# Cross attentions of two layers computed head by head instead of through folded weights

## The diff under test

Layers 1 and 2 no longer call `fold_context` and `cross_attention` (layer 3 still does). A single stage, `heads_attention`, makes block-diagonal keys and values from the context, and for each tile computes the queries (float32, bias added by ScalarE when they leave PSUM), the scores as one float32 product for each span of heads in a bank on top of a float32r row for the mask, the exponentials, and the product of their transposes with narrow values of 16 + 1 columns for each head. The column of ones gives the sums; VectorE divides the 256 output columns as they leave PSUM. They are turned, and multiplied with the gated output weights. The bias of the output is a float32r row again. The diff, cut to its core:

```diff
+def heads_attention(nc, g, dram, layer):
+
+    BK = B * NKEY
+    dh = D // NH
+    scale = dh ** -0.5
+    OWN = P // dh
+    GROUPS = NH // OWN
+    COLS = OWN * NKEY
+    PAD = P
+    WIDE = 3
+    V = dh + 1
+    SUM = dh
+    VALUE_FILLS = B * HKC // 2
+    K_BANK, V_BANK, VALUE_RING = 0, 1, (2, 3)
+    SC, SCBUF, PT, XQ, MIX, OUT = 0, 4, 4, 5, 6, 7
+    PT_FILLS = ((0, 4), (4, 4), (8, 2))
+    RANGES = (((0, 0, 6),), ((0, 6, 8), (1, 8, 12)), ((1, 12, 16),))
+    ps = g.ps
...
+        own, own_keys = st.sb("own", [P, OWN]), st.sb("own_keys", [P, HKC, WIDE])
+        ones, mask_w = st.sb("ones", [33, P], F32R), st.sb("mask_w", [33, B, HPB, NKEY], F32R)
+        bo_w, zero_w = st.sb("bo_w", [33, B, D], F32R), st.sb("zero_w", [33, NH * V], F32R)
+        keys = st.sb("keys", [P, GROUPS, B, COLS])
+        values = st.sb("values", [P, GROUPS, B, PAD + COLS + PAD])
+        values_w = st.sb("values_w", [P, B, HKC, WIDE, V])
+        xT, qT = st.sb("xT", [P, 2, DC, P]), st.sb("qT", [P, 2, GROUPS, P])
+        probs, probsT = st.sb("probs", [P, 2, NH, NKEY]), st.sb("probsT", [P, 2, HKC, P])
+        row_max, one_over = st.sb("row_max", [P, NH]), st.sb("one_over", [P, NH])
+        mixed, mixedT = st.sb("mixed", [P, NH, dh]), st.sb("mixedT", [P, GROUPS, P])
...
+            def turn_x(n):
+                pe.wait_ge(xn_ready, n + 1)
+                if n:
+                    pe.wait_ge(q_ready, n)
+                for c in range(DC):
+                    last = nc.tensor.transpose(ps[:, XQ, c * P:(c + 1) * P], xn[:, n, c * P:(c + 1) * P], g.ident[:])
+                last.then_inc(x_turned, 1)
+
+            def queries(n):
+                pe.wait_ge(xT_ready, n + 1)
+                for gi in range(GROUPS):
+                    for c in range(DC):
+                        last = nc.tensor.matmul(ps[:, XQ, D + gi * P:D + (gi + 1) * P], wq[:, c, gi * P:(gi + 1) * P], xT[:, n % 2, c, :],
+                                                start=(c == 0), stop=(c == DC - 1))
+                last.then_inc(q_psum_ready, 1)
+
+            def scores(n, j):
+                fill = 3 * n + j
+                if j == 0:
+                    pe.wait_ge(q_ready, n + 1)
+                if fill >= SCBUF:
+                    pe.wait_ge(centred, fill - SCBUF + 1)
+                heads, out = score_bank(n, j)
+                width = heads.stop - heads.start
+                nc.tensor.matmul(out, ones[:], mask_w[:, n // TB, 0:width, :].rearrange("p h k -> p (h k)"), start=True, stop=False)
+                for gi, first, end in RANGES[j]:
+                    last = nc.tensor.matmul(out[:, (first - heads.start) * NKEY:(end - heads.start) * NKEY], qT[:, n % 2, gi, :],
+                                            keys[:, gi, n // TB, (first - gi * OWN) * NKEY:(end - gi * OWN) * NKEY],
+                                            start=False, stop=((gi, first, end) == RANGES[j][-1]))
+                last.then_inc(scored, 1)
+
+            def turn_probs(n, k):
+                first, chunks = PT_FILLS[k]
+                if k == 0:
+                    pe.wait_ge(exp_done, n + 1)
+                if 3 * n + k:
+                    pe.wait_ge(pT_ready, 3 * n + k)
+                flat_probs = probs[:, n % 2].rearrange("p h k -> p (h k)")
+                for i in range(chunks):
+                    c = first + i
+                    w = P if c < HKC - 1 else HK_LAST
+                    last = nc.tensor.transpose(ps[0:w, PT, i * P:(i + 1) * P], flat_probs[:, c * P:c * P + w], g.ident[:])
+                last.then_inc(pT_psum_ready, 1)
+
+            def attend(n):
+                pe.wait_ge(pT_ready, 3 * n + 3)
+                if n:
+                    pe.wait_ge(mixed_ready, n)
+                nc.tensor.matmul(ps[:, MIX, 0:NH * V], ones[:], zero_w[:], start=True, stop=False)
+                for c in range(HKC):
+                    w = P if c < HKC - 1 else HK_LAST
+                    first, heads = own_window(c)
+                    last = nc.tensor.matmul(ps[:, MIX, first * V:(first + heads) * V], probsT[0:w, n % 2, c, :],
+                                            values_w[0:w, n // TB, c, 0:heads, :].rearrange("p h v -> p (h v)"),
+                                            start=False, stop=(c == HKC - 1))
+                last.then_inc(attended, 1)
+
+            def turn_mixed(n):
+                pe.wait_ge(mixed_ready, n + 1)
+                if n:
+                    pe.wait_ge(tile_done, n)
+                flat_mixed = mixed[:].rearrange("p h d -> p (h d)")
+                for gi in range(GROUPS):
+                    last = nc.tensor.transpose(ps[:, OUT, gi * P:(gi + 1) * P], flat_mixed[:, gi * P:(gi + 1) * P], g.ident[:])
+                last.then_inc(mixedT_psum_ready, 1)
+
+            def project(n):
+                pe.wait_ge(mixedT_ready, n + 1)
+                if n == 0:
+                    pe.wait_ge(wo_ready, B)
+                for gi in range(GROUPS):
+                    nc.tensor.matmul(ps[:, OUT, D:2 * D], mixedT[:, gi, :], wo_gated[:, n // TB, gi, :], start=(gi == 0), stop=False)
+                nc.tensor.matmul(ps[:, OUT, D:2 * D], ones[:], bo_w[:, n // TB, :], start=False, stop=True).then_inc(y_ready, 1)
...
+            for f in range(VALUE_FILLS):
+                b, c0 = f // (HKC // 2), 2 * (f % (HKC // 2))
+                if f >= len(VALUE_RING):
+                    pe.wait_ge(value_emptied, f - len(VALUE_RING) + 1)
+                out = ps[:, VALUE_RING[f % len(VALUE_RING)], :]
+                for c in (c0, c0 + 1):
+                    w = P if c < HKC - 1 else HK_LAST
+                    for gi in range(GROUPS):
+                        if gi * COLS < c * P + w and (gi + 1) * COLS > c * P:
+                            at = PAD + c * P - gi * COLS
+                            last = nc.tensor.matmul(out[0:w, (c - c0) * D + gi * P:(c - c0) * D + (gi + 1) * P], values[:, gi, b, at:at + w],
+                                                    g.ident[:], start=True, stop=True)
+                last.then_inc(value_filled, 1)
+            pe.wait_ge(k_ready, GROUPS)
+            pe.wait_ge(constants, 6)
+            pe.wait_ge(value_emptied, VALUE_FILLS)
+            for j in range(3):
+                scores(0, j)
+            for n in range(TILES):
+                if n + 1 < TILES:
+                    scores(n + 1, 0)
+                if n + 2 < TILES:
+                    turn_x(n + 2)
+                turn_probs(n, 0)
+                if n:
+                    turn_mixed(n - 1)
+                if n + 1 < TILES:
+                    scores(n + 1, 1)
+                turn_probs(n, 1)
+                if n + 1 < TILES:
+                    scores(n + 1, 2)
+                turn_probs(n, 2)
+                if n:
+                    project(n - 1)
+                if n + 2 < TILES:
+                    queries(n + 2)
+                attend(n)
+            turn_mixed(TILES - 1)
+            project(TILES - 1)
...
+            def turned_x(n):
+                act.wait_ge(x_turned, n + 1)
+                nc.scalar.activation(xT[:, n % 2].rearrange("p c n -> p (c n)"), ps[:, XQ, 0:D], ACT.Copy).then_inc(xT_ready, 1)
+
+            def queries(n):
+                act.wait_ge(q_psum_ready, n + 1)
+                for gi in range(GROUPS):
+                    last = nc.scalar.activation(qT[:, n % 2, gi, :], ps[:, XQ, D + gi * P:D + (gi + 1) * P], ACT.Identity,
+                                                scale=scale, bias=q_bias[:, gi:gi + 1])
+                last.then_inc(q_ready, 1)
...
+            def turned_mixed(n):
+                act.wait_ge(mixedT_psum_ready, n + 1)
+                if n:
+                    act.wait_ge(y_ready, n)
+                nc.scalar.activation(mixedT[:].rearrange("p g n -> p (g n)"), ps[:, OUT, 0:D], ACT.Copy).then_inc(mixedT_ready, 1)
...
+            act.wait_ge(constants, 1)
+            for n in range(2):
+                turned_x(n)
+                queries(n)
+            for f in range(VALUE_FILLS):
+                b, c0 = f // (HKC // 2), 2 * (f % (HKC // 2))
+                act.wait_ge(value_filled, f + 1)
+                src = ps[:, VALUE_RING[f % len(VALUE_RING)], :]
+                for c in (c0, c0 + 1):
+                    w = P if c < HKC - 1 else HK_LAST
+                    first, heads = own_window(c)
+                    at = (c - c0) * D + first * dh
+                    last = nc.scalar.activation(values_w[0:w, b, c, 0:heads, 0:dh],
+                                                src[0:w, at:at + heads * dh].rearrange("p (h d) -> p h d", h=heads), ACT.Copy)
+                last.then_inc(value_emptied, 1)
+            exponent(0)
+            act.wait_ge(o_loaded, 16)
+            act.wait_ge(gate_ready, B)
+            for b in range(B):
+                nc.scalar.activation(wo_gated[:, b].rearrange("p g n -> p (g n)"), wo[:].rearrange("p g n -> p (g n)"), ACT.Copy,
```

(93 more changed lines are left out.)

112 lines of the change are left out of this document (added).

## The computation

```python
def _L1_xattn_ref(query, key, value, mask, Wq, bq, Wk, bk, Wv, bv, Wo, bo):
    q = _split_heads(query @ Wq + bq)      # 16 heads of 16
    k = _split_heads(key @ Wk + bk)        # 77 keys
    v = _split_heads(value @ Wv + bv)
    logits = jnp.einsum('bhqd,bhkd->bhqk', q, k) / jnp.sqrt(jnp.float32(DH))
    logits = logits + mask * -1000000000.0
    attn = jax.nn.softmax(logits, axis=-1)
    out = jnp.einsum('bhqk,bhkd->bhqd', attn, v)
    out = out.transpose(0, 2, 1, 3).reshape(query.shape[0], -1, D)
    return out @ Wo + bo

x = x + jnp.tanh(g_xattn[1]) * _L1_xattn_ref(_layernorm(x, axis=-1), ctx_1024, ctx_1024, ...)
```

## Where the time went without the edit

| | us |
|---|---|
| median of 3 timed runs | 3370.19 (3363.88 to 3384.74) |
| profiled execution's own time | 3390.26 |
| its span | 3388.4 |
| PE busy | 2803.0 (83%) |
| DVE busy | 2131.7 (63%) |
| ACT busy | 1090.7 (32%) |

### Its profile

How to read it: one execution, slowest core, us unless ns; L and a number is a source line. 1 busy time by engine, 2 the same in 40 slices (tenths; PEclk the granted TensorE clock), 3 DMA queues, 4 the chain that set the end, 5 groups by cost and what they waited for, 6 DMA issues and landing times. The chain is left out here.

```text
span 3388.4 us, 57762 instructions
## 1 busy us (share of the span) xinstructions
PE 2803.0 (83%) x23906; PEld 2353.9 (69%) x23906; DVE 2131.7 (63%) x5564; ACT 1090.7 (32%) x2036; POOL 305.7 (9%) x276
## 2 busy tenths in 40 slices
PE   5997985999679869999999999886785488885995
PEld 3885774999647658878887888786673244445995
DVE  4335565777555557787788678865575556626774
ACT  3222221666322221122112212221231145542663
POOL 0000001344100000000000000001000000001552
PEclk8997996999869979999999999998897679976998
DMA  2000002556300030000000000001000300002664
GB/s 61 1 1 16 1 1 84 196 207 214 123 13 1 1 131 2 2 2 2 2 2 1 2 2 1 2 2 52 1 1 13 115 28 30 30 4 96 211 211 156
DMA packets 59107, 171.10 MB, mean 50 GB/s; under 512 B 14171, under 2 KB 39774, under 8 KB 52446
## 3 DMA queue, kind: packets, MB, share of 16 engines
q0 software_dynamic: 15456, 110.90, 9.4%
q1 hardware_dynamic: 43390, 56.51, 5.0%
HBM read 140.91 MB, written 26.21 MB: 49 GB/s over the span
## 5 line engine op out<-in xcount | busy, mean ns | idle before, releaser
L1264 PE MATMUL ps<-ex_xT,ex_parts 128*115 128x256 f32 (+1 forms) x2760 | 356.4, 286 | 19.1 <-DVE ex_parts L1352 15.8
L1264 PEld LDWEIGHTS ps<-ex_xT,ex_parts 128*115 128x115 f32 (+1 forms) x2760 | 338.9, 185 | 23.8 <-issue 19.6
L1522 PE MATMUL ps<-pk_valueT,pk_hot 128*64 128x32 f32 x8192 | 307.4, 263 | 11.0 <-ACT pk_valueT L1605 11.0
L1522 PEld LDWEIGHTS ps<-pk_valueT,pk_hot 128*64 128x64 f32 x8192 | 305.0, 154 | 14.0 <-ACT pk_valueT L1605 14.0
L1591 ACT ACTIVATE pk_hidden<-ps 128x512 f32<-128x512 f32 x128 | 76.4, 597 | 689.9 <-PE ps L1495 689.9
L1495 PE MATMUL ps<-pk_xT,pk_down 128*128 128x128 f32 x2048 | 248.7, 279 | 6.6 <-ACT pk_valueT L1605 6.6
L2195 DVE TENSOR_REDUCE ah_partial<-ps 128x8 f32<-128x1024 f32 (+2 forms) x192 | 178.4, 955 | 115.6 <-PE ps L2069 113.5
L1495 PEld LDWEIGHTS ps<-pk_xT,pk_down 128*128 128x128 f32 x2048 | 238.2, 193 | 14.0 <-ACT pk_valueT L1605 12.6
L1705 DVE TENSOR_TENSOR pk_hidden<-pk_hidden,ps 128x512 f32<-128x512 f32 x128 | 88.1, 688 | 250.4 <-PE ps L1522 250.4
L1532 PE MATMUL ps<-pk_up,pk_hidden 128*128 128x256 f32 x1024 | 225.3, 381 | 12.7 <-DVE pk_hidden L1705 12.7
L392 PE MATMUL ps<-xa_values_w,xa_probsT 128*128 128x256 f32 x960 | 226.1, 392 | 3.2 <-ACT xa_probsT L441 3.2
(11 more groups left out here) (337 smaller groups left out, 4569.5 us busy)
## 6 DMA issues: line engine op xcount, KB each, us to landing
ex_results<-result SPq DMA_DIRECT2D x32, 256.0 KB, 2.9
q_parts<-ph_qkT SPq DMA_DIRECT2D x12, 512.0 KB, 4.1
ah_q<-q_parts SPq DMA_DIRECT2D x32, 192.0 KB
normal<-rt_rows SPq DMA_DIRECT2D x2, 2048.0 KB, 7.6
pk_down<-in_L_ffn_down SPq DMA_DIRECT2D x1, 4096.0 KB, 18.4
pk_up<-in_L_ffn_up SPq DMA_DIRECT2D x1, 4096.0 KB
ah_k<-k_parts SPq DMA_DIRECT2D x16, 192.0 KB
g_x<-in_x SPq DMA_DIRECT2D x1, 2048.0 KB
```

The costliest lines, as they stand in the source:

```text
L1264: last = nc.tensor.matmul(ps[0:R, bank, j * SLOTS:(j + 1) * SLOTS], parts[:, b % 2, left, w:w + R], xT[:, b % 2, right, k, :], start=(k + ...
L1522: last = nc.tensor.matmul(ps[half * KEYS:(half + 1) * KEYS, W + n % WBUF, i * HALF:(i + 1) * HALF], hot[:, n % RING, i, :], valueT[:, half ...
```

## Forecast, written ahead of the run

The prediction took TensorE to bound the loop of both changed layers. It summed 25 us a layer in the loop and 37 ahead of it, 2 x (25 + 37) = 124 us, to 3246 us, between 3200 and 3290.

## Timing with the edit

Run time went down by 3.2%.

The kernel takes 3263.84 us (median of 4 runs, 3256.34 to 3265.93) against 3367.45 us before (median of 4 as well): a ratio of 0.9678, 95% interval 0.9641 to 0.9716. It became faster by about 104 us.

The account below looks back on a forecast made before the run.

Parts of the forecast that it names:

- Faster, by about 124 us to 3246 us, between 3200 and 3290: Whole kernel: 2 x (25 + 37) = 124 us gained; chance of faster by over 1% 0.92.
- TensorE bounds the loop, VectorE's saved sum and division count for nothing there: Loop of layers 1 and 2: TensorE busy 152.8 of 169 us in layer 1, VectorE 95; TensorE remains the limit.
- Ahead of the loop 37 us a layer: From the end of spread keys and values to the first sum: 67 us before, 30 estimated after.
- the other work that the prediction names: Ahead of the loop before: the folded scores' split, a long bias row, a barrier and slow first tiles; no separate sizes.
- the low clock there: Ahead of the old loop: slow first tiles at a clock of 0.65, listed within the 67 us.
- A tile of the new loop costs 9.6 us, so 15 steps gain 25 us a layer: New loop on TensorE: 9.6 us a tile against 11.24 before; a layer's loop loses 15 x 1.6 = 25 us.
- priced at 0.27 us for a wide one: New loop on TensorE: a float32r row taken at 0.27 us, as the old loop's pace.
- scores were put at 3.0 us: New loop on TensorE: scores 3.0 us a tile, at 0.23 us for each of two passes of a 256-column float32 product.
- the narrow values at 2.1: New loop on TensorE: narrow values 2.1 us a tile, as 20 short passes held by weight loads.
- output at 1.1: New loop on TensorE: output product 1.1 us a tile.
- the turns were put at 2.3 us: New loop on TensorE: turns of x, probabilities and mixed rows 2.3 us a tile, at 0.15 us a turn.
- The strongest way to the other side: New loop: gaps from narrow products drop the clock to 1.2 GHz, some 18 us a tile, 130 us added; slower 0.04.

Follow-up runs that it names:

- without the rows: The kernel after without the three mask rows and the output's bias row in layers 1 and 2 (zero row kept): 3203.23 us, ratio to before 0.9525.

## Looking back

### Why the prediction was right, and where it was off

The main cause: the change takes work away from TensorE, in the loop over the tiles and in the stretch ahead of it, and TensorE set the length of both. By the traces each of the two layers gained 58.3 us. Two thirds lie ahead of the loop, from the stage's start to the first tile's sum: 88.2 to 49.6 us in layer 1, 91.5 to 49.7 in layer 2. One third lies in the loop, where a tile fell from 11.36 to 10.27 us.

**Faster, by about 124 us to 3246 us, between 3200 and 3290.** Measured 3263.84 us against 3367.45; the sign and the range held, the gain was 104 us timed and 117 in the two stages' traces.

**TensorE bounds the loop, VectorE's saved sum and division count for nothing there.** Right. With the sum and the division taken out of the old kernel alone, 3.1 us of VectorE a tile, the steps stayed at 11.36 us and the kernel took 3364.25 us beside 3376.61; what it gained came ahead of the loops. With the products of the values widened again in the new kernel alone, a step took 12.70 us instead of 10.27 and the kernel 3331.88. So the loop's gain lies on TensorE: the values fell from 4.43 to 2.35 us a tile, the scores from about 5.0 to 3.53, and a wait of 0.7 us went; queries, output, zero row and the turns of the mixed rows added 3.2 us. Without the narrow values the new loop would be slower than the old one.

**Ahead of the loop 37 us a layer.** Right: 38.6 and 41.8. In layer 1, from the end of the spread values and keys to the first score product the old kernel took 29.1 us (288.5 to 317.6), for folding and the stage break, and the new one 7.7 (289.6 to 297.3). TensorE was busy 22.17 of the 23 us from 289 to 312, so the folding on TensorE set this stretch; of the other work that the prediction names, the bias row took 4.2 us of TensorE, but its long work on VectorE ended at 310.0 us, before TensorE's last folded values at 313.5, and set nothing. From there to the first sum the times were 37.9 and 20.7 us. Of these 17 us about 7 are the clock: with thirteen empty transposes in TensorE's wait at the stage break the old kernel's granted clock stayed at 1.00 through the scores of the first two tiles, where it had fallen to 0.50, and its first sum came 7.2 us earlier. Another 3.4 us are the sum and division in the first chain, measured by leaving them out of the old kernel alone; the two were not tried together. The remaining 7 are only argued: the old program fills the scores of two tiles before it turns the first tile's probabilities. The prediction had named the low clock there without giving it a share.

On the clock, the Trainium skill's page "TensorE: Matmul & The Clock Gate", section "Part 1: The HAM clock gate", says that the throttled state is the default and that activity releases it. The runs agree where TensorE waits: 5.40 us of waiting put into the new kernel ahead of its first scores brought the granted clock from 1.00 to 0.50, and its first sum came 3.4 us later than the wait alone explains. The dips told in the last section, with TensorE busy, don't follow from it.

**A tile of the new loop costs 9.6 us, so 15 steps gain 25 us a layer.** The tile is the term that was mis-sized: it measured 10.27 us. Two errors of opposite sign stand behind the 0.67 us. The rows for mask, bias and zeros were priced at 0.27 us for a wide one, a seventh of a bank of seven products; that mean hid that six products took 0.24 each and the row 0.41. The new tile has five such rows instead of three, at 0.31 to 0.41 us: scores were put at 3.0 us and took 3.53, the narrow values at 2.1 and with their zero row 2.67, output at 1.1 and 1.27. Against that the turns were put at 2.3 us and took 1.71, since they were priced by the length of their records (0.60 for four) and not from start to start (0.36). That 9.6 came as near as this is in part luck.

The loop gained 19.7 and 16.5 us instead of 25. Of this, 3.1 and 6.3 us are dips of the clock, told below. The dearer tile would account for 10 us and the shortfall that is left is only 2.2 a layer, because the last two steps of the new loop, where less work is left, took 6.59 and 5.7 us; the prediction had counted 15 equal ones. That too is luck.

What makes the rows dear is shown: with the rows laid over all 128 partitions instead of 33, and nothing else changed, a tile takes 8.64 us and the kernel 3200.43. It is not the columns, which were the same, but the operand of 33 partitions between operands of 128: the weight loads on both sides of it then start behind idle time instead of following under the matmul before.

The Trainium skill's page "TensorEngine Tiling (Array Packing)", section "Key Properties", says: "Changing tiling mode (not just tile) drains the TensorE". The 0.17 and 0.22 us of idle weight loads around each short row look like such a drain; but the profile doesn't name a mode, so that 33 partitions select another one is not shown here.

That weight loads hold the narrow values fits the trace: 20 passes start 0.118 us apart (2.35 / 20), those of 34 and of 51 columns alike, so their columns don't set the pace; with 272 columns a pass took 0.23. No run changes the loads alone. The Trainium skill's page "TensorE: Matmul & The Clock Gate", section "LDWEIGHTS (loading the stationary operand)", gives columns over 1.2 GHz, an estimate of 0.107 us for 128 columns; the trace is near it.

**The strongest way to the other side: the clock falls to 1.2 GHz through the whole loop, and the time is about 3500 us.** It didn't. The narrow products left no gaps by TensorE's records, and the granted clock was 0.96 and 0.95 in the two loops, with the dips told below.

### What to carry to other kernels

Price each product by its own start-to-start time, not by the mean of a group: a short operand (here 33 partitions among 128) can cost nearly three times what its columns suggest, and padding it with zeros can be the cheaper form. Where a stage break leaves TensorE waiting, add to the wait what follows at the half clock (here 3.4 us after a wait of 5.4, and 7.2 us at the old stage break). When one engine bounds a loop, count only that engine's work: 3.1 us a tile taken from VectorE moved nothing, and 2.1 us taken from TensorE's values made the difference between a slower loop and a faster one.

### What the runs showed of the hardware that was not expected

A row of ones over 33 partitions between products of 128 partitions made a tile 1.63 us longer for five rows, about 0.33 us a row, beside the same row over 128 partitions. The reason inside the engine stays open. It isn't every change in the number of partitions: the last products of each tile's values hold 80 partitions, and their weight loads show no idle time, where those of the mask rows do (kernel after, loads of 340 to 460 us in layer 1: count, busy, mean ns, idle time before).

```profile
L862 PEld LDWEIGHTS ps<-xh_mask_w,xh_ones 33*128 33x128 f32 x33 | 6.2, 189 | 4.5 <-issue 4.0
L890 PEld LDWEIGHTS ps<-xh_values_w,xh_probsT 80*128 80x128 f32 x24 | 3.6, 191 | 0.0
```

Where between 33 and 80 the cost begins, no run here shows.

The granted clock also dropped inside the new loop while TensorE had no idle time by its records. The windows of layer 1 in the kernel after (length, busy by engine with counts, granted clock, DMA share, GB/s):

```profile
410.00:414.00 4.00, 4.00 (x31) 3.57 (x30) 0.89 (x3) 1.74 (x3) 0.00 (x0) 1.00 0.01 4
414.00:418.00 4.00, 4.00 (x14) 2.49 (x13) 1.32 (x3) 1.25 (x3) 0.00 (x0) 0.65 0.00 0
418.00:422.00 4.00, 4.00 (x11) 2.69 (x11) 1.19 (x2) 0.60 (x1) 0.00 (x0) 0.50 0.01 4
```

The step in which this fell took 13.42 us instead of 10.27. It happened once in layer 1 and twice in layer 2, 9.4 us in all. The profiles with the pause, with wide values, without the rows and with full rows have no such step in the middle of a loop, so no run here ties it to the kernel, and what set it off stays open.
